# A cross-attention and gene-gated block: TensorE's order, PSUM banks, norm placement and the top-32 mask

## The diff under test

TensorE's pass is reordered so that operations of one kind stand next to each other (transposed scores 1 and 0, values 0 and 1, transposed scores 3 and 2, scores 0 to 2). PSUM is handed out by bank instead of by fixed role. Both norms are centred by ScalarE without their scale; the scale (a GpSimd power as before) is applied when q and the logits are read out of PSUM, and for the kept copy by GpSimd. The negative sign is put into the weights. VectorE's masking pass is gone: ScalarE takes a second exponential of the logits with the top 32 removed, GpSimd subtracts it from the first, and the sum comes from an exponential of the 32 top values. In the set-up, the weights of k and v arrive and are split separately and in smaller pieces, and the work on positions and constants is ordered anew. The engines' loops reach one pass deeper on all but TensorE.

```diff
-        score_a, score_b, dense, gene = ps("score_a"), ps("score_b"), ps("dense"), ps("gene")
+        psum = [ps(f"psum{n}") for n in range(4)]
+        BANK = {"posT": 0, "gene_wT0": 1, "k": 1, "gene_wT1": 2, "v": 2, "oT0": 3, "yT": 3,
+                "ctxT": 4, "eT": 4, "logits0": 4, "row_maxT": 4, "up": 4, "down": 5, "logits1": 5,
+                "q": 5, "attnT": 6, "proj": 6, "xT": 6, "oT1": 7}
+        PAIR = {"duT": 0, "o": 0, "scores0": 0, "scoresT1": 0, "scoresT2": 0, "wcT1": 0, "scores2": 1,
+                "scoresT0": 1, "scores3": 2, "wcT2": 2, "scores1": 3, "scoresT3": 3, "wcT0": 3, "wcT3": 3}
...
 # GpSimd
             def keep(t):
...
-                pool.tensor_copy(kept_of(t), yn[:]).then_inc(s_kept, 1)
+                pool.tensor_tensor(kept_of(t), yn[:], rstd2[:].broadcast_to([P, DIM]), ALU.mult).then_inc(s_kept, 1)
+
+            def mask(t):
+                pool.wait_ge(s_rexp, t + 1)
+                pool.wait_ge(s_gexp, t + 1)
+                pool.tensor_tensor(gene_w, gene_w, rest, ALU.subtract).then_inc(s_gw, 1)
...
 # ScalarE
+            def center_x(t):
+                act.wait_ge(s_mv1, t + 1)
...
+                nc.scalar.activation(xn[:], slot(t), ACT.Identity, bias=mv1[:, 0:1], scale=-1.0).then_inc(s_xn, 1)
...
-                nc.scalar.activation(qk_sb[:, 0:DIM], dense[:, 0:DIM], ACT.Copy).then_inc(s_q_sb, 1)
+                act.wait_ge(s_rstd1, t + 1)
+                nc.scalar.activation(qk_sb[:, 0:DIM], bank("q"), ACT.Copy, scale=rstd1[:]).then_inc(s_q_sb, 1)
...
+            def center_y(t):
...
+                nc.scalar.activation(yn[:], slot(t), ACT.Identity, bias=mv2[:, 0:1], scale=-1.0).then_inc(s_yn, 1)
...
+            def sum_top(t):
...
+                nc.scalar.activation(top_exp[:], top[:], ACT.Exp, bias=neg_top[:],
+                                     accum_out=gene_sum[:]).then_inc(s_tsum, 1)
+            def exp_rest(t):
...
+                nc.scalar.activation(rest, rest, ACT.Exp, bias=neg_top[:]).then_inc(s_rexp, 1)
...
 # VectorE
-            def norm1_apply(t):
...
-                nc.vector.tensor_scalar(xn[:], slot(t), mv1[:, 0:1], rstd1[:], ALU.subtract,
-                                        ALU.mult).then_inc(s_xn, 1)
-            def norm2_apply(t):
...
-                nc.vector.tensor_scalar(yn[:], slot(t), mv2[:, 0:1], rstd2[:], ALU.subtract,
-                                        ALU.mult).then_inc(s_yn, 1)
-            def mask(t):
...
-                nc.vector.scalar_tensor_tensor(gene_w, rest, REMOVED, gene_w, ALU.is_equal, ALU.mult,
-                                               accum_out=gene_sum[:]).then_inc(s_gw, 1)
...
+                if t2 is not None:
+                    group_max(t2, 0)
+                    group_max(t2, 1)
+                    group_max(t2, 2)
+                    group_max(t2, 3)
+                if t4 is not None:
+                    find_top(t4, 0)
+                if t3 is not None:
+                    attn_lo(t3)
+                if t4 is not None:
+                    remove_top(t4, 0)
+                if t2 is not None:
+                    neg_max_lo(t2)
...
```

More of the change, by code:

```diff
@@ L229, in first, with only, upto, run @@
             return isinstance(t, int) and t == 0
+        def only(t, *tiles):
+            return isinstance(t, int) and t in tiles
+        def upto(t, tile):
+            return not (isinstance(t, int) and t > tile)
         def hold(eng):
             eng.wait_ge(s_trig, 1)
-        def run(eng, lags, iteration):
+        def run(eng, lags, iteration, counts=()):
             def tiles(i):
@@ L243, in run @@
             with eng.Fori(lags + 1, TILES) as i:
+                for n in counts:
+                    eng.to_reg(i - n)
                 iteration(*(i - n if n else i for n in range(lags)))
@@ L293, in next_x @@
             def next_x(t):
+                if not isinstance(t, int):
+                    for count in (t * 16, (t + 1 - XSLOTS) * 16):
+                        sp.to_reg(count)
                 sp.wait_ge(s_x, t * 16)
@@ L652, in _ @@
+            trig_tables()
+            center_x(0)
+            for k in range(CK):
+                wk_hi(k)
+            for k in range(CK):
+                wv_hi(k)
+            for k in range(XK):
+                wq_hi(k)
             ctx_hi(0)
@@ L884, in _ @@
-            last.then_inc(s_split_kv, 1)
-            ctx_lo(0)
-            dve.wait_ge(s_wq_h, 1)
-            for k in range(XK):
-                last = nc.vector.scalar_tensor_tensor(
-                    wq_l[:, k].rearrange("p (two a) -> p two a", two=2),
-                    wq_raw[:, k * DIM:(k + 1) * DIM].rearrange("p (a two) -> p two a", two=2), 0.25,
-                    wq_h[:, k].bitcast(f32).rearrange("p (two a) -> p two a", two=2), ALU.mult, ALU.subtract)
-            last.then_inc(s_split_q, 1)
@@ L894, in iteration @@
-            def iteration(t0, t1, t2, t3, t4, t5):
+            def iteration(t0, t1, t2, t3, t4, t5, t6):
+                if t4 is not None:
+                    residual(t4)
+                if t5 is not None:
+                    remove_top(t5, 1)
+                if t4 is not None:
+                    norm2_stats(t4)
+                if t5 is not None:
+                    find_top(t5, 2)
+                if t6 is not None:
+                    e_lo(t6)
+                    invert_sum(t6)
+                if t5 is not None:
+                    remove_top(t5, 2)
+                    find_top(t5, 3)
+                if later(t1):
+                    ctx_lo(t1)
+                if t4 is not None:
+                    y_lo(t4)
+                if t6 is not None:
+                    combine(t6)
+                if t3 is not None:
+                    normalise(t3)
+                if later(t1):
+                    x_lo(t1)
+                if t5 is not None:
+                    remove_top(t5, 3)
@@ L945, in _ @@
+            for k in range(CK):
+                wk_lo(k)
+            for k in range(CK):
+                wv_lo(k)
+            ctx_lo(0)
+            for k in range(XK):
+                wq_lo(k)
             x_lo(0)
@@ L949, in _ @@
             scale_up()
-            norm1_apply(1)
-            wcT_lo(1)
-            for k in range(2, 4):
+            for k in range(1, 4):
                 wcT_lo(k)
@@ L1003, in transpose_x @@
                 pe.wait_ge(s_xn, t + 1)
[L1004 to L1007 removed]
+                if only(t, 1):
+                    pe.wait_ge(s_split_wcT, 4)
                 for k in range(XK):
[L1009 removed]
+                    last = nc.tensor.transpose(bank("xT")[:, k * P:(k + 1) * P], xn[:, k * P:(k + 1) * P], ident[:])
                 last.then_inc(s_xT, 1)
@@ L1043, in scores @@
+                if not first(t):
+                    pe.wait_ge(s_mx[0], t)
+                three_pass(bank("k"), (cT_h, cT_l), (columns(wkv_h, 0), columns(wkv_l, 0)), CK).then_inc(s_k, 1)
+            def project_v(t):
+                if first(t):
+                    pe.wait_ge(s_split_v, 2)
+                three_pass(bank("v"), (cT_h, cT_l), (columns(wkv_h, 512), columns(wkv_l, 512)), CK).then_inc(s_v, 1)
             def scores(t, g):
                 if g == 0:
-                    for n in range(2):
-                        pe.wait_ge(s_turned[n], 16 * (t + 1))
@@ L1064, in transpose_max @@
             def transpose_max(t):
-                for g in range(GROUPS):
-                    pe.wait_ge(s_mx[g], t + 1)
-                nc.tensor.transpose(score_a[:, 0:P], row_max[:], ident[:]).then_inc(s_rmT, 1)
+                pe.wait_ge(s_mx[1], t + 1)
+                pe.wait_ge(s_mx[2], t + 1)
+                pe.wait_ge(s_mx[3], t + 1)
+                nc.tensor.transpose(bank("row_maxT")[:, 0:P], row_max[:], ident[:]).then_inc(s_rmT, 1)
             def scoresT(t, g):
                 if g == 0:
+                    if later(t, 2):
+                        pe.wait_ge(s_wTr[1], t - 2)
+                elif g == 1:
                     pe.wait_ge(s_shift, (t + 1) * 32)
-                elif g >= 2:
-                    pe.wait_ge(s_ex[g - 2], t + 1)
+                    if later(t, 2):
+                        pe.wait_ge(s_wTr[0], t - 2)
+                    if only(t, 0, 1, 2):
+                        pe.wait_ge(s_k_sb, t + 2)
+                elif g == 3:
+                    if not first(t):
+                        pe.wait_ge(s_x1, t)
                 for r in range(GH):
@@ L1140, in logits @@
-                if n == 1 and (not isinstance(t, int) or t >= 2):
-                    pe.wait_ge(s_t2, t - 1)
-                three_pass(gene[:, n * 512:(n + 1) * 512], (yT_h, yT_l),
+                if n == 0:
+                    if later(t, 1):
+                        pe.wait_ge(s_t2, t - 1)
+                    if only(t, 0, 1):
+                        pe.wait_ge(s_cT_l, t + 4)
+                elif n == 1:
+                    pe.wait_ge(s_yT_l, t + 1)
+                    if later(t, 1):
```

(58 more changed lines are left out.)

632 lines of the change are left out of this document (317 added, 315 removed).

## What the kernel has to compute

```python
def block(x, ctx, pos, ...):                      # x (16,128,512), ctx (16,128,256)
    h = layernorm(x)
    q, (k, v) = h @ Wq, split(ctx @ Wkv)          # 32 heads of 16
    q, k = rope(q, pos), rope(k, pos)
    w = softmax(q @ k.T / 4)                      # per head, 128x128
    x = x + (w @ v) @ Wout + bout
    y = layernorm(x)
    xn = y * rsqrt(mean(y * y) + eps) * norm_w
    logits = (xn @ Wc.T) / clip(temperature, 0.1) # (.., 1024)
    top, idx = top_k(logits, 32)
    e = softmax(top) @ genes[idx]                 # (.., 64)
    return x + tanh(e @ Wd.T) * xn * (e @ Wu.T) * scale
```

## Baseline

| what | before |
|---|---|
| time, median of 3 runs (range) | 527.66 us (527.11 to 529.24) |
| the profiled execution's own time / its span | 528.95 us / 527.0 us |
| TensorE busy (weight loads apart) | 457.6 us, 87% |
| VectorE busy | 416.1 us, 79% |
| ScalarE busy | 258.1 us, 49% |
| GpSimd busy | 262.2 us, 50% |
| MAX8, x64, mean of one | 78.0 us, 1218 ns |
| MATCH_REPLACE8, x64, mean of one | 77.3 us, 1208 ns |
| row maxima of 128x1024 scores, mean of one | 1215 to 1217 ns |
| GpSimd tensor op on 128x512 float32, mean of one | 1284 to 1288 ns |
| exponential of 128x1024 on ScalarE, mean of one | 1021 to 1028 ns |

### Profiler output for the unedited kernel

How to read it: one execution, slowest core, us unless ns; L and a number is a source line. 1 busy time by engine, 2 the same in 40 slices (tenths; PEclk the granted TensorE clock), 3 DMA queues, 4 the chain that set the end, 5 groups by cost and what they waited for, 6 DMA issues and landing times. The chain is left out here.

```text
span 527.0 us, 10932 instructions
## 1 busy us (share of the span) xinstructions
PE 457.6 (87%) x3866; PEld 336.8 (64%) x3866; DVE 416.1 (79%) x644; ACT 258.1 (49%) x386; POOL 262.2 (50%) x263
## 2 busy tenths in 40 slices
PE   1727698999999999999999999999999999796734
PEld 0525465677776767676777777777677776565523
DVE  3574274989898989899998989898989897866680
ACT  2641626374737374645555463647464737243111
POOL 0453527282919292928374655647382919110111
PEclk9967699999999999999999999999999999979776
DMA  7940504141322314050505050505041321200000
GB/s 266 283 90 18 95 1 89 25 87 26 69 64 51 84 30 103 21 109 21 109 21 109 21 109 21 109 9 113 9 92 38 73 59 37 65 23 1 21 20 21
DMA packets 81754, 34.45 MB, mean 65 GB/s; under 512 B 73136, under 2 KB 75200, under 8 KB 81728
## 3 DMA queue, kind: packets, MB, share of 16 engines
q1 hardware_dynamic: 80768, 33.05, 27.1%
q10 hardware_dynamic: 960, 1.05, 0.6%
HBM read 12.86 MB, written 4.19 MB: 32 GB/s over the span
## 5 line engine op out<-in xcount | busy, mean ns | idle before, releaser
L830 DVE MAX8 top<-stage_b 128x8 f32<-128x1024 f32 x64 | 78.0, 1218 | 32.3 <-ACT stage_b L579 32.1
L396 POOL TENSOR_TENSOR rstd<-var,minus_half 128x1 f32<-128x1 f32 x16 | 8.8, 550 | 178.1 <-DVE var L804 178.1
L838 DVE MATCH_REPLACE8 stage_b<-top,stage_b 128x1024 f32<-128x1024 f32 x64 | 77.3, 1208 | 0.0
L367 POOL TENSOR_TENSOR stage_b<-stage_b,cos_t 128x512 f32<-128x512 f32 x32 | 41.2, 1288 | 37.0 <-issue 25.5
L994 PE MATMUL gene<-wcT_h,yT_h 128*128 128x512 f32 x128 | 53.9, 421 | 1.1 <-DVE yT_l L817 1.1
L994 PE MATMUL gene<-wcT_l,yT_h 128*128 128x512 f32 x128 | 51.8, 405 | 0.0
L994 PE MATMUL gene<-wcT_h,yT_l 128*128 128x512 f32 x128 | 51.6, 403 | 0.0
L1101 PE MATMUL dense<-stage_a,v_ext 128*32 128x128 f32 x1024 | 42.6, 287 | 2.8 <-ACT stage_a L552 2.1
L536 ACT ACTIVATE parts<-turned 128x1024 f16<-128x1024 f32 x32 | 33.8, 1057 | 19.1 <-POOL turned L380 19.1
L765 DVE TENSOR_REDUCE row_max<-score_a 128x8 f32<-128x1024 f32 x32 | 38.9, 1217 | 4.8 <-PE score_a L1060 4.8
L765 DVE TENSOR_REDUCE row_max<-score_b 128x8 f32<-128x1024 f32 x32 | 38.9, 1215 | 3.7 <-PE score_b L1060 3.5
(11 more groups left out here) (149 smaller groups left out, 1129.2 us busy)
## 6 DMA issues: line engine op xcount, KB each, us to landing
x_ring<-x_dram SPq DMA_DIRECT2D x16, 256.0 KB, 2.6
out_dram<-x_ring SPq DMA_DIRECT2D x16, 256.0 KB, 2.5
ctx_sb<-ctx_dram SPq DMA_DIRECT2D x16, 128.0 KB, 2.5
stage_a<-L_ffn_Wc_dram SPq DMA_DIRECT2D x1, 2048.0 KB, 10.1
stage_b<-L_xattn_Wq_dram ACTq DMA_DIRECT2D x1, 1024.0 KB, 5.9
stage_b<-L_xattn_Wkv_dram SPq DMA_DIRECT2D x1, 1024.0 KB, 9.3
stage_b<-L_xattn_Wout_dram SPq DMA_DIRECT2D x1, 1024.0 KB, 12.5
genes_sb<-L_ffn_genes_dram SPq DMA_DIRECT2D x2, 256.0 KB, 5.2
```

The costliest lines, as they stand in the source:

```text
L367: pool.tensor_tensor(halves(qk_cos), halves(qk_sb), trig(cos_t, t), ALU.mult).then_inc(s_cosm[n], 1)
L830: nc.vector.max(top[:, 8 * n:8 * n + 8], logit if n == 0 else rest).then_inc(s_top[n], 1)
L838: nc.vector.match_replace(rest, top[:, 8 * n:8 * n + 8], logit if n == 0 else rest, REMOVED).then_inc(s_rem[n], 1)
```

## Expected

The prediction took the steady stretch to be bound by TensorE's order. From 527.7 us it subtracted 16 us for the steady tiles and 4 us for the set-up, with the drain unchanged, giving 507.7: 508 us, range 494 to 526 us.

## On the chip

Change in run time: -3.6%.

The kernel after takes 508.42 us (median of 4 runs, 506.49 to 512.45) against 528.18 us for the kernel before in the same comparison (4 runs, 527.11 to 529.24). The ratio is 0.9636 with a 95% interval of 0.9572 to 0.9700, that is 3.6% faster.

A forecast was written before the change was run, and what follows sets the result against it.

The forecast's parts named there:

- the price of a change between kinds of matmul: Steady stretch, TensorE: putting one float16 group between float32r matmuls costs about 0.29 us; about 3.5 insertions fewer save 1.0 us a tile.
- the set-up: Before the steady stretch, TensorE busy only 10.71 of 20 us: splitting k's weights ahead of v's starts it earlier, saving 4 us.
- the drain: End of the kernel: the shorter norm chain and the longer mask about cancel, so no change was put in the sum.
- a group of eight float16 matmuls: TensorE, steady stretch: the group itself was estimated at about 0.25 us, subtracted to get the insertion cost of 0.29 us.
- 19 and 12 changes: TensorE's changes of matmul kind in a pass, counted before and after the change; about 3.5 insertions less.
- the 1.7 us of open idle per 100 us: TensorE, steady stretch: this idle is 0.45 us a tile, of which freer banks may save a part, say 0.1.
- VectorE's relief: Steady stretch: VectorE loses about 3.7 us a tile (both norm applications and the mask), which only buys slack and some robustness.
- The steady sum: Steady stretch: 1.1 us saved on each of 15 tiles, 16 us in all.
- The shorter norm chain: In the drain: it was to about cancel the longer mask made by ScalarE, then GpSimd over 1,024 columns.
- The way to the other side: Steady passes: row maxima 2.5 us late cost 1.4 us more a tile, ending at 545 us; slower overall had chance 0.17.
- The row-maximum chain: Steady pass: from the last maximum through its transfer about 5.5 us, against about 5.8 us of project_q and project_out on TensorE.

## Afterwards

### Why the prediction was right, and where it was not

The forecast was 508 us with a range of 494 to 526 us, and 508.4 us were measured. The direction held, and so did the price of a change between kinds of matmul. That the number fits to 0.4 us is luck: the steady pass gained 1.96 us where 1.1 were forecast, the early passes took a third of that back, the set-up gave nothing of the 4 us forecast for it, and the drain lost 3.5 us.

**The main cause.** The kernel was bound by TensorE's fixed order in the steady passes, and the change shortens a pass from 27.65 to 25.69 us with the same matmuls. The new order with its PSUM banks gives 1.18 us of it by itself: with both norms and the mask back on VectorE the pass was 26.47 us and the kernel took 513.4 us. About half of the 1.96 us is changes between kinds of matmul. There are 18 of them in a pass before and 11 after, and when ten changes were put back into the kernel after by scattering the score matmuls, a pass grew by 1.51 us (to 27.20) and the kernel took 532.1 us. At 0.15 us each, seven changes are 1.06 of the 1.96 us. This is an estimate, since the price was measured between scores and logits only. Counted by the part of the array that is used (128x128, 64x128, 128x32), which is what costs by the rows, it is 17 and 11 changes and 0.9 us. The forecast had 0.29 us for an insertion (two changes) by distances between starts; 0.30 was measured. The 0.25 us that it took for a group of eight float16 matmuls had no row behind it, and 0.26 is what the 24 in one run show (0.77 / 3). It had counted 19 and 12 changes, and only the difference mattered. What the new PSUM banks give without the new order no run shows.

**The waits were mis-sized.** The step "the 1.7 us of open idle per 100 us are 0.45 us a tile, of which freer banks may save a part, say 0.1" took the profile's idle time for all the waiting there was. A float32r matmul is recorded with 0.39 us and the next one starts 0.23 us behind it, so gaps up to 0.16 us are hidden and longer ones look shorter. Some 0.9 us a pass are left for waits (1.96 - 1.06). Of it, 0.55 us went with two waits side by side, as far as the two edits cut them: VectorE's attention output, behind its top-32 rounds, and ScalarE's exponentials. With VectorE's norms and mask cut down the old kernel's pass fell to 27.36 us; with two exponentials halved it stayed at 27.65; with both it fell to 27.10. Some 0.35 to 0.5 us remain. They are the size of two stands in the old order: ahead of the output's transposes (0.45 us behind the last transpose of the gene weights instead of 0.11), where only one group of four separates them from the values that they need, and ahead of the transposed row maxima (0.50 us behind the product before them instead of 0.33). That these are the cause was read from the trace, and no run took them away.

**VectorE's relief was put down as slack only.** The forecast said that it "only buys slack, and with VectorE some robustness". With the new order kept and the norms and the mask back on VectorE the pass was 26.47 us and the kernel 513.4 us: 0.78 us of the pass needs the relief, since TensorE otherwise waits for the row maxima. That run took back 2.3 us a pass of VectorE's relief. In the old order 1.4 us of relief, with norms and mask cut down, were worth only 0.29 us. Since the two are not of one size, that order and relief need each other is likely, and not shown. By busy time the change took 3.4 us a tile from VectorE and gave 2.3 to ScalarE and 2.2 to GpSimd; 3.7, 3 and 3 were forecast. The mask alone isn't what is needed: with it alone back on VectorE the pass was 25.70 us and the kernel took 508.8 us.

**The steady sum.** 15 x 1.1 = 16 us were forecast; the 15 tiles gained 20.1 us in the trace. It would be 29 us at 1.96 each. Some 6 of the missing 9 us lie in the first three tiles: from the transfer of k of the first to that of the fourth it is 81.5 us (34.3 to 115.8) instead of 81.2. There TensorE ran at a lower mean granted clock (0.59 and 0.73 in the windows 40 to 60 and 60 to 80 us, against 0.67 and 0.89 before), after waits in which it had stood idle, and the second tile's scores waited 2.99 us for k, which they did not before. What each of these costs was not separated. The other 3.3 us lie in three passes behind them that took 26.7 to 26.9 us, because the transfer that turns k landed late (below): from the last product of logits1 to the scores it is 1.41, 1.63 and 1.39 us there and 0.33 in the steady passes, and all other groups keep their lengths.

**The set-up gained nothing.** The step "splitting k's weights ahead of v's starts it earlier, which I put at 4 us" failed. Project_k of the first tile does begin 0.45 us earlier (16.34 instead of 16.79 us). But the first scores wait for k to be turned, which was issued at 34.3 us in both, at the end of a chain of rope and splits that shares its engines with the gene weights. They began at 38.99 instead of 39.29 us. Work ahead of a later meeting point was shortened, and low TensorE use in a window was taken as a sign that it could be.

**The drain got 3.5 us longer, and was forecast unchanged.** The chain of the mask is read directly. This is the timeline of the last tile, before and then after:

```profile
509.98 1.21 DVE L838 MATCH_REPLACE8 stage_b<-top,stage_b 128x1024 f32<-128x1024 f32 x1
...
511.22 1.23 DVE L850 SCALAR_TENSOR_TENSOR stage_a<-stage_b,stage_a 128x1024 f32<-128x1024 f32 x1
...
512.51 0.90 PE L1152 MATMUL gene<-ident,stage_a 128*128 128x128 f32 x3 [6.31 <-DVE stage_a L850]
```

```profile
492.80 1.21 DVE L956 MATCH_REPLACE8 stage_b<-top,stage_b 128x1024 f32<-128x1024 f32 x1
...
494.05 1.15 ACT L669 ACTIVATE stage_b<-stage_b,neg_top 128x1024 f32<-128x1024 f32 x1 [2.38 <-DVE stage_b L956]
...
495.27 2.34 POOL L449 TENSOR_TENSOR stage_a<-stage_a,stage_b 128x1024 f32<-128x1024 f32 x1 [1.04 <-ACT stage_b L669]
...
497.67 0.69 PE L1270 MATMUL psum<-ident,stage_a 128*128 128x128 f32 x2 [6.91 <-POOL stage_a L449]
```

From the last MATCH_REPLACE8 to the transposes it is 4.87 us instead of 2.53. The shorter norm chain didn't cancel this 2.34 us, as the forecast had it. The whole 3.5 us belong to the new division of the work: with the new order kept and both norms and the mask back on VectorE, the drain was 80.3 us again (429.8 to 510.1), as in the kernel before, with the last tile's k as late as in after (1.29 and 1.23 us of idle time). In that kernel it is 2.57 us from the last MATCH_REPLACE8 to the transposes, so 2.3 us are the mask. The last residual add comes 37.7 us behind the last transfer of k there and 38.8 us in after, which is the greater part of the rest. With the mask alone put back the drain was 84.7 us, but there the last tile's k came later still (2.13 us).

**The way to the other side didn't open.** The row-maximum chain was feared to come 2.5 us late in each pass. The second of the two transfers that write the row maxima was issued at 313.30 us and the transposed scores began at 316.14, straight behind project_out's last matmul at 315.82. TensorE didn't wait for it.

### What to carry to other kernels

Where TensorE looks 98% busy, take the distances between starts over one pass instead of the busy share, and count how often the kind of matmul changes: here 0.15 us a change between scores and logits, and seven fewer come to about half of a 7% shorter pass. By the rows it is the change of the part of the array in use that costs, so a change of type within one part can stay. A wait that is seen is worth what a run without it gives, not its length, since another may lie beside it: 0.37 us of visible stand gave 0.00 us until a second wait was taken away too. Relief of an engine at 89% should be judged together with the new order: 1.4 us of it were worth 0.29 us a pass under the old order and 2.3 us were worth 0.78 under the new. And a run that leaves work out should be read for how much it left out: 64 columns instead of 512 took 0.86 us instead of 1.10 to 1.16.

### What the runs showed of the hardware that was not expected

The transfer that turns k takes longer to land in some passes of the kernel after. View by tile, windows 157 to 188 us (a late one) and then 300 to 326 us (steady passes):

```profile
L350 SPq DMA_TRANSPOSE kT<-parts x1: 3213/3213/3213, 167.2 to 167.2; - x1
...
DMA to landing us min/median/max: 6.5/6.5/6.5
```

```profile
L350 SPq DMA_TRANSPOSE kT<-parts x2: 2451/2505/2559, 298.5 to 324.3; - x2
...
DMA to landing us min/median/max: 4.6/4.6/4.7
```

It landed at about 167.2 + 6.5 = 173.7 us and the score matmuls began at 173.79, 1.24 us of it shown as idle. In the steady passes it lands at 324.3 + 4.6 = 328.9 us, just ahead of the 329.02 us at which the scores stand in line: the new order left this transfer a margin of 0.1 us. The late ones are those issued at 141.3, 167.2 and 194.4 us (5.5, 6.5 and 6.1 us to landing), the second tile's (5.5) and the last tile's (5.9); the other eleven took 4.3 to 5.1 us, and all 16 of the kernel before 4.3 to 5.1. It isn't straight code against the loop of the queue's program: the one of 194.4 us is issued in the loop's first pass, and one issued at 115.8 us in straight code landed in 4.3. The cause stays open. Instructions are fetched by transfers too (27 packets of the two instruction queues over the span, none between 211 and 429 us), but the kernel before fetches them in the same stretch, at 199.5 us for one, and its transfer issued at 198.3 us landed in 4.5.
